# A transformer layer on one core: score and output matmuls of attention issued in batches of two steps

### Which function is being tuned?

```python
def attention(x, Wq, Wk, Wv, Wo, bo):            # x = layernorm(input)
    q = rope((x @ Wq.T).reshape(b, n, 16, 16).transpose(0, 2, 1, 3))
    k = rope((x @ Wk.T).reshape(b, n, 16, 16).transpose(0, 2, 1, 3))
    v = (x @ Wv.T).reshape(b, n, 16, 16).transpose(0, 2, 1, 3)
    scores = einsum('bhqd,bhkd->bhqk', q, k) / 16 + causal_mask   # 0 or -10000
    out = einsum('bhqk,bhkd->bhqd', softmax(scores), v)
    return out.transpose(0, 2, 1, 3).reshape(b, n, 256) @ Wo.T + bo

x = x + attention(layernorm(x))
x = x + experts(layernorm(x))     # top 2 of 8, gelu, widths 256 -> 128 -> 256
```

### What does the change do?

In `attend`, TensorE's order of issue changes. Before, the stream in the steady state is two calls of scores, then the outputs of one step. After, it is four calls of scores (two steps), then the outputs of two steps. The waits inside `scores` and `outputs`, the slots and the buffers are as before, and so are the streams of the other engines.

```diff
-                    scores(0)
-                    scores(1)
-                    scores(2)
-                    for n in range(SB):
-                        if n + 1 < SB:
-                            scores(2 * n + 3)
-                        if n >= 1:
+                    for n in range(0, SB, 2):
+                        for m in range(2 * n, 2 * n + 4):
+                            scores(m)
+                        if n >= 2:
+                            outputs(n - 2)
                             outputs(n - 1)
-                        if n + 2 < SB:
-                            scores(2 * n + 4)
+                    outputs(SB - 2)
                     outputs(SB - 1)
```

### What did one profiled run look like?

How to read it: one execution, slowest core, us unless ns; L and a number is a source line. 1 busy time by engine, 2 the same in 40 slices (tenths; PEclk the granted TensorE clock), 3 DMA queues, 4 the chain that set the end, 5 groups by cost and what they waited for, 6 DMA issues and landing times. The chain is left out here.

```text
span 2014.1 us, 37603 instructions
## 1 busy us (share of the span) xinstructions
PE 1794.1 (89%) x11815; PEld 858.4 (43%) x11815; DVE 996.7 (49%) x1785; ACT 1465.9 (73%) x1875; POOL 829.6 (41%) x795
## 2 busy tenths in 40 slices
PE   5677736999999999999999999999966999999998
PEld 4555531222222222222222222222215888888887
DVE  6888864233323323323323323323324878877877
ACT  3544535998998997998988988989964556556554
POOL 2777663323323323323323322332324655555552
PEclk8888877999998998999999999999987999999999
DMA  4666689066056156245236326425101122122110
GB/s 138 188 190 195 194 161 222 11 95 93 14 84 94 21 77 93 30 70 93 39 60 93 49 51 94 61 49 82 51 7 42 33 62 62 31 62 62 31 42 32
DMA packets 120842, 159.21 MB, mean 79 GB/s; under 512 B 11452, under 2 KB 97636, under 8 KB 118372
## 3 DMA queue, kind: packets, MB, share of 16 engines
q1 hardware_dynamic: 120676, 157.11, 37.6%
HBM read 98.35 MB, written 58.72 MB: 78 GB/s over the span
## 5 line engine op out<-in xcount | busy, mean ns | idle before, releaser
L783 ACT ACTIVATE b_probs<-bank 128x1024 f32<-128x1024 f32 (+3 forms) x1280 | 1043.7, 916 | 110.9 <-PE bank L740 102.4
L797 POOL TENSOR_TENSOR b_probs<-b_probs,b_tri 128x256 f32<-128x256 f32 x512 | 367.6, 742 | 810.4 <-ACT b_probs L783 810.3
L740 PE MATMUL bank<-shared 96*128 96x512 bf16 (+3 forms) x2560 | 608.4, 358 | 71.6 <-issue 61.1
L756 PE MATMUL bank<-b_probs,shared 128*32 128x512 f32 (+3 forms) x5120 | 611.9, 551 | 10.5 <-POOL b_probs L797 10.5
L740 PEld LDWEIGHTS bank<-shared 96*128 96x128 bf16 x2560 | 190.9, 99 | 678.3 <-ACT b_probs L783 488.7
L813 DVE COPY b_o<-bank 128x512 f32<-128x512 f32 x64 | 44.3, 692 | 789.8 <-PE bank L756 789.8
L1445 DVE SCALAR_TENSOR_TENSOR shared<-bank,c_gates,shared 128x256 f32<-128x256 f32 x512 | 217.9, 474 | 67.5 <-PE bank L1158 67.4
L1303 POOL TENSOR_TENSOR c_hid<-shared,c_hid 128x512 fp32r<-128x512 f32 x128 | 165.4, 1294 | 193.1 <-ACT c_hid L1250 193.0
L819 DVE RECIPROCAL b_sums<-b_sums 128x512 f32<-128x512 f32 x64 | 214.6, 3353 | 2.2
L1147 PE MATMUL bank<-c_xnT,c_w 128*128 128x512 f32 x768 | 203.4, 402 | 8.0 <-DVE c_xnT L1345 8.0
L1247 ACT ACTIVATE shared<-bank,c_b 128x512 f32<-128x512 f32 x128 | 88.4, 690 | 165.9 <-PE bank L1147 165.2
(11 more groups left out here) (116 smaller groups left out, 1256.4 us busy)
## 6 DMA issues: line engine op xcount, KB each, us to landing
shared<-parts_dram SPq DMA_DIRECT2D x192, 256.0 KB, 13.9
parts_dram<-shared SPq DMA_DIRECT2D x96, 256.0 KB, 2.6
v_dram<-shared SPq DMA_DIRECT2D x64, 256.0 KB, 3.0
shared<-v_dram SPq DMA_DIRECT2D x16, 1024.0 KB, 25.3
a_x<-x SPq DMA_DIRECT2D x16, 512.0 KB, 3.9
att_dram<-b_on SPq DMA_DIRECT2D x256, 32.0 KB, 2.6
shared<-att_dram SPq DMA_DIRECT2D x16, 512.0 KB, 4.7
shared<-x SPq DMA_DIRECT2D x16, 512.0 KB, 5.5
```

Of the source, the lines that this page charges most:

```text
L740: mm = pe.matmul(slot(m)[:, h, off:CH], k_sb[u][:, j, kb * P:(kb + 1) * P], q_sb[u][:, j, c * CH + off:(c + 1) * CH], start=True, stop=True)
L756: mm = pe.matmul(bank[2 * HD * j:2 * HD * (j + 1), 6 + c % 2, off:CH], v_sb[u][:, kb, j, :], probs[(2 * n + j // 2) % PB][:, j % 2, off:CH ...
L783: nc.scalar.activation(probs[m % PB][:, :, off:CH], slot(m)[:, :, off:CH], ACT.Exp, scale=1.0 / HD).then_inc(probs_ready, 1)
L797: nc.gpsimd.tensor_tensor(probs[m % PB][:, :, off:off + P], probs[m % PB][:, :, off:off + P], tri_sb[:], ALU.mult).then_inc(probs_masked, 1)
```

### How long did it take before?

| | |
|---|---|
| median of 3 runs | 2014.2 us (2010.17 to 2016.14) |
| span of the profiled execution | 2014.1 us |
| TensorE matmul busy | 1794.1 us (89%) |
| TensorE weight load busy | 858.4 us (43%) |
| ScalarE busy | 1465.9 us (73%) |
| VectorE busy | 996.7 us (49%) |
| GpSimd busy | 829.6 us (41%) |

### Did it help?

The kernel now needs 5.0% more time.

| | before | after |
|---|---|---|
| median | 2012.2 us (2007.27 to 2016.14, 4 runs) | 2115.4 us (2113.71 to 2116.37, 4 runs) |
| span of the profiled execution | 2014.1 us | 2113.5 us |
| ScalarE busy | 1465.9 us (73%) | 1458.4 us (69%) |
| TensorE matmul busy | 1794.1 us (89%) | 1782.4 us (84%) |
| idle of ScalarE ahead of exponentials, whole span | 102.4 us | 219.3 us |

The ratio is 1.0505 (95% interval 1.0482 to 1.0527): the kernel became slower by 5%. The busy time of both engines fell a little, so the 103 us are idle time.

What follows compares the result with a forecast made beforehand. TensorE was taken as the limit, just ahead of ScalarE. Per 40 steps, full pairs lose 2.2 us and diagonal ones 3.5 us; times 16, some 85 to 90 us more, giving 2100 us (2055 to 2135).

Steps and rivals of the forecast that it cites:

- the wait of the fourth scores: In attention, with only three score slots, a batch's fourth scores wait for the exp of its first; ScalarE goes idle.
- The length of the loop: Fourth scores through outputs and next scores to exp and hand-over: 4.2 us, against 3.93 us for two steps before.
- The full pairs: Pairs of full-width steps in attention: those just behind the diagonal lose nothing; in all 2.2 us lost per 40 steps.
- The diagonal pairs: Pairs on the diagonal: about 7.1 us against 6.2 us per chunk, as short exps bridge less; 3.5 us per 40 steps.
- The strongest way to the other side: In attention, overlapping hand-overs keep ScalarE fed: about 0.17 us less per pair, 1960 us; chance of faster 0.08.
- The saved switches: TensorE between scores and outputs: one of two switch pairs per two steps goes, about 0.28 us.

### Why was the prediction right, and what its sum had wrong?

The measured outcome is that the kernel became 103 us slower (2012.2 to 2115.4 us). The prediction said 2100 us, in a range of 2055 to 2135 us.

**The main cause is the wait of the fourth scores, as predicted.** Scores have three slots in PSUM, so the scores of call m need exponential m - 3. With four calls in a row the fourth needs the first exponential of its own batch, and only behind it come two groups of outputs and the next scores. ScalarE has three exponentials to bridge this, and it runs dry, for 0.42 us in each round. Two comparisons show it. With three slots as before, the fourth scores alone moved between the two output groups brought the time from 2115.4 to 2040.1 us, 75 of the 103 us. And with the two heads of a call in one bank, which makes room for more slots, the changed order took 2117.8 us while it still waited for exponential m - 3 and 1979.4 us once it waited for m - 4: 138 us for the wait. The same slot more gave the old order, that of the kernel before, 24 us (2011.6 to 1988.1 us).

**The length of the loop was right term by term.** For two full steps (a pair) it was summed from the trace before as 4.2 us: fourth scores and switch (what TensorE loses between scores and outputs) 0.56 us, two output groups and switch 1.84, scores to exponential 0.72, exponential and hand-over 1.10. The trace after shows 0.54, 1.85, 0.72 and 1.08, in sum 4.19 us, against 3.93 us before.

**The full pairs were the term that was mis-sized.** The prediction took TensorE as the limit in every full pair of the kernel before, at 3.93 us, let the one behind the diagonal lose nothing and the others some 0.25 us, 2.2 us per group of 40 steps. They lose 3.64 us. The trace before shows that the second full pair of a chunk took 3.62 us and the third 3.81 us: the narrow outputs of the diagonal let TensorE get ahead, and ScalarE was the limit there. After the change only the first pair keeps this (3.63 us in both kernels); the second takes 4.23 us and loses 0.61 us, the third 0.38 us, the later ones 0.26 us.

**The diagonal pairs were nearly right.** They were forecast to take 7.1 us in place of 6.2 us per chunk, 3.5 us per group. They take 7.10 us in place of 6.25 to 6.37 us in the three longer chunks and 6.47 in place of 5.85 us in the shortest, 2.9 us per group. So one term was 1.4 us too small and the other 0.6 us too large, and part of the miss cancelled. Together a group loses 6.57 us, and 16 groups 105 us. The prediction's own terms, 2.2 and 3.5 us, give 91 us for 16 groups, where it wrote 85 to 90 us.

**A second cause was not told apart from the first.** Of the 103 us, 28 us are still there when the fourth scores no longer wait for their own batch (2040.1 against 2011.6 us measured beside it). They come from the lag: outputs now run up to two steps behind their scores, so that scores and outputs of unequal width stand side by side around the diagonal. With all steps computed at full width the same order took 2140.3 us and the old order 2142.1 us: with equal widths nothing is left. With the narrow steps the cost of a chunk of 16 steps lies just behind the diagonal, in its second and third full pair (3.99 and 3.93 us instead of 3.62 and 3.81 us), where TensorE issues one more call of scores ahead of the first wide outputs and is held by the slots: its waits for exponentials from 500 to 1450 us are 21.4 us there, 8.3 us before and 1.2 us at full width. That these waits make up all of the 28 us, and that the two causes simply add up to the 103 us, was not shown. GpSimd's masks were still in the full-width kernels and in those with a fourth slot, and waits for them are small in the changed kernel (3.0 us of TensorE from 500 to 1450 us), so they are not the cause.

**The strongest way to the other side did not happen, but its ingredients are real.** It was that ScalarE stays fed, TensorE keeps the switches saved, and the time falls to 1960 us. It took 0.17 us off a pair for this; four exponentials of 0.93 us, its own figure, would be 3.72 us and 0.21 us off. The saved switches show in the trace after: two output groups in a row take 1.85 us, where one took 1.00 us, so a group without its switch takes 0.85 us and the switch is some 0.15 us. The page "TensorEngine Tiling (Array Packing)" of the Trainium skill, section Key Properties, says that a change of tiling mode drains the engine; scores here use the full width of the array and outputs tiles of 32 columns. The trace agrees in so far as each such change costs some 0.15 us; no run here separates the drain from the rest of that time. Once there was a fourth slot, TensorE ran its rounds in 3.69 us, even less than that case supposed. Yet the total was 1979.4 us, and the old order with four slots took 1988.1 us, only 9 us more: ScalarE's exponentials alone take 26.88 us of a 16-step chunk of 27.98 us, so that there is little left for TensorE to give.

Why four slots could not simply be had: scores use six banks, three slots of two, and the outputs two more. The Trainium skill's page "PSUM — Partial Sum Buffer", section Specifications (TRN2), gives 8 banks per partition of 512 fp32 values each; the kernel's own tensor takes 8 banks of 512 values. The runs with a fourth slot had room for it only because they dropped one head of each pair.

### What carries over to other kernels?

Before work is put into batches between two engines, walk the ring of buffers: if a batch of n calls needs more buffers than there are, its last calls wait for the other engine's answer to its first ones, and whatever stands behind them in program order is added to that loop. Sum the loop and set it beside the work that the other engine has in hand meanwhile. Do so for each kind of step, and read the old time of each kind from the trace: the full steps just behind the narrow ones ran faster than the steady ones here (3.62 us a pair against 3.93 us), and had more to lose. A longer lag between producer and consumer pairs steps of unequal size. A saved switch is worth only what the other engine's own floor leaves, which was read here from ScalarE's busy time per chunk.

### What did the hardware show that was not expected?

An exponential of 128x1024 elements that read one bank twice was as fast as one that read two banks: with three slots and the changed order, rows of four took 3.77 us in both kernels, and the whole kernels 2117.8 us (one run) and 2115.4 us. Exponentials of this size in an unbroken row start every 0.90 to 0.92 us (3.61 to 3.63 us for four) though each is recorded with 1.05 us in the mean in the kernel before and with 1.02 us for the first of a row. A sum of single durations makes ScalarE's floor some 15% too high.
